# Layer 2 of a graph network: the edges' products in float32r parts, the dense split shared between ScalarE and VectorE

### What is the reference?

```python
h = jnp.maximum(_layernorm(x), 0.0)
xn = _bn(h, g0, be0)
h = _bn(relu(_gcn_conv(xn, src, dst, ew, W1, b1, n)), g1, be1)                       # 128 -> 256
h = _bn(relu(_graph_conv(h, src, dst, ew, Wrel2, brel2, Wroot2, n)), g2, be2)         # 256 -> 256
h = _bn(relu(_graph_conv(h, src, dst, ew, Wrel3, brel3, Wroot3, n)), g3, be3)         # 256 -> 128
return x + h

def _graph_conv(x, src, dst, ew, Wrel, brel, Wroot, n):
    agg = segment_sum(ew[:, None] * x[src], dst, num_segments=n)
    return agg @ Wrel + brel + x @ Wroot
```

### What does the change do?

- The Wrel2 and Wroot2 products of the edge chunks are split as the dense ones were. ScalarE copies the summed messages and the destination features to float32r tops (`sum_top`, `hd_top`), VectorE subtracts for the rests (`sum_rest`, `hd_rest`), and Wrel2 gets its own parts in the fold after layer 1. The edges' source product stays float32.
- The dense tops are cast by ScalarE instead of VectorE, two casts after the relu of unit 2 and two after that of unit 3 of the tile two positions earlier. The rests are written in place over `dn_hi`. The dense products stand two positions behind the load's stage instead of one.
- The edges' destination rows load one chunk earlier; the mask row has its own load and semaphore in the old place. Stream order is now edges, dense, edges' tops and rests of the next chunk.
- `ones`, `zero_row` and `moments` move to shorter-lived allocations.

```diff
-        wparts = [sb(f"wroot2_{n}", [C, 2, H1], FR) for n in ("top", "rest")]
+        wparts = [None, None] + [[sb(f"wroot{n}_{part}", [C, 2, k * C], FR) for part in ("top", "rest")] for n, k in ((2, 2),)]
+        wrel_parts = [sb(f"wrel2_{part}", [C, 2, H1], FR) for part in ("top", "rest")]
...
-            spl = ph.slots("dn_split", NS)
+            tp, spl = ph.slots("dn_top", NS), ph.slots("dn_rest", NS)
             split = n == 2
-            ahead = late + split
+            ahead = late + 2 * split
             hi = ph.sb("dn_hi", [C, NS, kb, W])
             if split:
-                top, rest = (ph.sb(f"dn_{x}", [C, 2, kb, W], FR) for x in ("top", "rest"))
+                top, rest = ph.sb("dn_top", [C, 2, kb, W], FR), hi.bitcast(FR)
+                w_top, w_rest = wparts[n]
...
-                        wait_use(pe, spl[j], i, 2 * kb * CH)
+                        wait_use(pe, spl[j], i, kb * CH)
...
-                            w_top, w_rest = wparts
                             terms = [(a[:, k, mc], b[:, k, cc]) for k in range(kb) for a, b in
-                                     ((w_top, top[:, j % 2]), (w_top, rest[:, j % 2]), (w_rest, top[:, j % 2]))]
+                                     ((w_top, top[:, j % 2]), (w_top, rest[:, j]), (w_rest, top[:, j % 2]))]
...
-                def relu(i, j):
-                    wait_use(act, sto[j], i - 1, 16)
-                    wait_use(act, st[j], i - 1, per)
-                    for u in range(per):
-                        m, c = divmod(u, CH)
+                def relu(u):
+                    m, c = divmod(u, CH)
+                    def evict(i, j):
+                        if u == 0:
+                            wait_use(act, sto[j], i - 1, 16)
+                            wait_use(act, st[j], i - 1, per)
                         wait_use(act, mm[j], i, per, u + 1)
                         act.activation(ho[:, j, m, c * CW:(c + 1) * CW], ps[:, u % 2, 0:CW],
                                        ACT.Relu, bias=bf[:, m:m + 1]).then_inc(rl[j], 1)
-                return NS, [(ahead, relu)], None
+                    return evict
+                def tops(c):
+                    def cast(i, j):
+                        if c == 0:
+                            wait_use(act, got[j], i, 16)
+                        i2, j2 = before(i, j, 2, NS)
+                        wait_use(act, mm[j2], i2, per, per - CH + c + 1)
+                        for k in range(kb):
+                            cc = slice(c * CW, (c + 1) * CW)
+                            act.activation(top[:, j % 2, k, cc], hi[:, j, k, cc], ACT.Copy).then_inc(tp[j], 1)
+                    return cast
+                stages = []
+                for u in range(per):
+                    stages.append((ahead, relu(u)))
+                    if split and u >= per - CH:
+                        stages.append((late, tops(u - per + CH)))
+                return NS, stages, None
             def vector(dve):
                 def statistics(i, j):
@@ -1049,27 +1070,17 @@
                     for j in range(NS):
                         dve.wait_ge(st[j], per * uses(NS, j))
-                return NS, [(ahead + 1, statistics)], end
-            def vector_split(dve):
-                def parts(i, j):
-                    wait_use(dve, got[j], i, 16)
-                    i2, j2 = before(i, j, 2, NS)
-                    wait_use(dve, mm[j2], i2, per)
-                    for u in range(kb * CH):
-                        k, c = divmod(u, CH)
-                        cc = slice(c * CW, (c + 1) * CW)
-                        x_u, top_u = hi[:, j, k, cc], top[:, j % 2, k, cc]
-                        dve.tensor_copy(top_u, x_u).then_inc(spl[j], 1)
-                        wait_use(dve, spl[j], i, 2 * kb * CH, 2 * u + 1)
-                        dve.tensor_tensor(rest[:, j % 2, k, cc], x_u, top_u.bitcast(FP), ALU.subtract).then_inc(spl[j], 1)
-                return NS, [(late, parts)], None
+                def rests(i, j):
+                    for c in range(CH):
+                        for k in range(kb):
+                            cc = slice(c * CW, (c + 1) * CW)
+                            wait_use(dve, tp[j], i, kb * CH, c * kb + k + 1)
+                            dve.tensor_tensor(rest[:, j, k, cc], hi[:, j, k, cc], top[:, j % 2, k, cc].bitcast(FP), ALU.subtract).then_inc(spl[j], 1)
+                return NS, [(ahead + 1, statistics)] + ([(late, rests)] if split else []), end
             work = dict(sync=sync, tensor=tensor, scalar=scalar, vector=vector, late=late)
-            return (dict(vector=vector_split, late=late), work) if split else work
+            return work
...
+                s_top, s_rest, d_top = (ph.sb(f"ed_{x}", [C, kb, CW], FR) for x in ("sum_top", "sum_rest", "hd_top"))
+                d_rest = hd_in.bitcast(FR)
+                s_tp, s_rs, d_tp, d_rs = (ph.slots(f"ed_{x}", slots) for x in ("sum_top", "sum_rest", "hd_top", "hd_rest"))
...
-                    sp.dma_start(mk[:, j, :], by_chunk(r_neg_edge)[k]).then_inc(in_c[j], 16)
+                def load_mask(i, j):
+                    wait_use(sp, mm_d[j], i - 1, mb)
+                    sp.sem_inc(gate_m, 1)
+                    sp.dma_start(mk[:, j, :], by_chunk(r_neg_edge)[i * slots + j]).then_inc(in_m[j], 16)
...
-                stages = [(l_src, load_source), (l_sum, load_rows), (l_dst, load_dst)]
+                stages = [(l_src, load_source), (l_sum, load_rows), (l_dst - (n == 2), load_dst), (l_dst, load_mask)]
...
+                def products(parts, top, rest, k, m):
+                    mc = slice(m * C, (m + 1) * C)
+                    return [(w[:, k, mc], b[:, k, :]) for w, b in ((parts[0], top), (parts[0], rest), (parts[1], top))]
                 def rel(i, j):
                     i1, j1 = before(i, j, 1, slots)
                     for m in range(mb):
                         wait_use(pe, rl_d[j1], i1, mb, m + 1)
                         for k in range(kb):
-                            wait_use(pe, scn[j], i, kb, k + 1)
-                            ins = pe.matmul(ps[:, BD + m, 0:CW], wrel[n][:, k, m * C:(m + 1) * C], se[:, j, k, :],
-                                            start=k == 0, stop=k == kb - 1)
+                            wait_use(pe, s_rs[j], i, kb, k + 1)
+                            for t, (a, b) in enumerate(products(wrel_parts, s_top, s_rest, k, m)):
+                                ins = pe.matmul(ps[:, BD + m, 0:CW], a, b, start=k == 0 and t == 0, stop=k == kb - 1 and t == 2)
...
-                    wait_use(pe, in_c[j], i, 32)
+                    wait_use(pe, in_m[j], i, 16)
+                    wait_use(pe, in_c[j], i, 16)
                     if n == 3:
                         wait_use(pe, scn[j], i, kb)
+                    else:
+                        wait_use(pe, d_rs[j], i, kb)
...
-                        terms = [(wfold[n][:, k, mc], hd_in[:, j, k, :]) for k in range(kb)]
+                        if n == 2:
+                            terms = [x for k in range(kb) for x in products(wparts[2], d_top, d_rest[:, j], k, m)]
+                        else:
+                            terms = [(wfold[n][:, k, mc], hd_in[:, j, k, :]) for k in range(kb)]
...
+                def sum_rest(i, j):
+                    i1, j1 = before(i, j, 1, slots)
+                    wait_use(dve, mm_r[j1], i1, mb)
+                    for k in range(kb):
+                        wait_use(dve, s_tp[j], i, kb, k + 1)
+                        dve.tensor_tensor(s_rest[:, k, :], se[:, j, k, :], s_top[:, k, :].bitcast(FP), ALU.subtract).then_inc(s_rs[j], 1)
+                stages = [(l_rel, sum_rest)] if n == 2 else []
+                stages += [(l_dst, statistics)]
...
-                stages = [(l_dst, table_out(0))] if n < 3 else []
+                def sum_top(i, j):
+                    i1, j1 = before(i, j, 1, slots)
+                    wait_use(act, mm_r[j1], i1, mb)
+                    for k in range(kb):
+                        wait_use(act, scn[j], i, kb, k + 1)
+                        act.activation(s_top[:, k, :], se[:, j, k, :], ACT.Copy).then_inc(s_tp[j], 1)
+                stages = [(l_rel, sum_top), (l_dst, table_out(0))] if n < 3 else []
...
+            def vector_parts(dve):
+                def hd_rest(i, j):
+                    for k in range(kb):
+                        wait_use(dve, d_tp[j], i, kb, k + 1)
+                        dve.tensor_tensor(d_rest[:, j, k, :], hd_in[:, j, k, :], d_top[:, k, :].bitcast(FP), ALU.subtract).then_inc(d_rs[j], 1)
+                return slots, [(l_dst - 1, hd_rest)], None
+            def scalar_parts(act):
+                def hd_top(i, j):
+                    i1, j1 = before(i, j, 1, slots)
+                    wait_use(act, in_c[j], i, 16)
+                    wait_use(act, mm_d[j1], i1, mb)
+                    for k in range(kb):
```

(35 more changed lines are left out.)

### Where does the old version spend its time?

How to read it: one execution, slowest core, us unless ns; L and a number is a source line. 1 busy time by engine, 2 the same in 40 slices (tenths; PEclk the granted TensorE clock), 3 DMA queues, 4 the chain that set the end, 5 groups by cost and what they waited for, 6 DMA issues and landing times. The chain is left out here.

```text
span 3635.6 us, 48909 instructions
## 1 busy us (share of the span) xinstructions
PE 2998.2 (82%) x11465; PEld 1794.4 (49%) x11465; DVE 2400.4 (66%) x5337; ACT 1848.2 (51%) x3090; POOL 1320.4 (36%) x1194
## 2 busy tenths in 40 slices
PE   3666599998998599999999999699999999454543
PEld 2565344544444366666666666344444444333432
DVE  6997487877778688888888888544444444433332
ACT  4998366766666255555555555234444443233331
POOL 1657554554552221112111110132222221166475
PEclk9999799999999799999999999899999999555555
DMA  5998488988887799999999998599999999899997
GB/s 196 345 344 282 163 319 304 332 310 292 308 312 290 200 333 344 345 338 339 338 340 343 344 342 324 177 323 363 356 358 355 353 355 332 303 367 362 382 357 233
DMA packets 351689, 1154.88 MB, mean 318 GB/s; under 512 B 56410, under 2 KB 104051, under 8 KB 301443
## 3 DMA queue, kind: packets, MB, share of 16 engines
q1 hardware_dynamic: 285168, 1075.40, 78.8%
q0 software_dynamic: 62656, 77.70, 11.6%
q10 hardware_dynamic: 3794, 1.03, 0.1%
HBM read 638.65 MB, written 515.28 MB: 317 GB/s over the span
## 5 line engine op out<-in xcount | busy, mean ns | idle before, releaser
L1175 POOL DMA_INDIRECT l_ed_gathered<-agg_rows,pos_cols x392 | 412.1, 1051 | 1490.8 <-PE l_ps L1187 733.2
L1035 ACT ACTIVATE l_dn_ho<-l_ps,bias_fold 128x512 f32<-128x512 f32 x588 | 404.4, 688 | 488.7 <-PE l_ps L1023 488.6
L1046 DVE BATCH_NORM_STATS2 bn_stats_all<-l_dn_ho 128x512 f32 (+1 forms) x588 | 370.9, 679 | 90.1 <-ACT l_dn_ho L1035 90.1
L685 PE MATMUL l_ps<-l_dn_columns,w_fold 128*128 128x512 f32 x784 | 387.6, 620 | 26.7 <-ACT l_dn_ho L720 26.6
L1526 POOL DMA_INDIRECT out<-out_rows_dst,out_cols x196 | 305.0, 1556 | 284.1 <-DMA out<-out_od_ot 183.6
L1023 PE MATMUL l_ps<-l_dn_hi,wroot_fold 128*128 128x512 f32 x784 | 349.5, 598 | 15.9 <-DMA l_dn_hi<-h_dense 15.9
L1547 PE MATMUL out_ps<-ident,out_od_hi 128*128 128x128 f32 x784 | 191.5, 425 | 189.1 <-ACT out_od_hi L1535 189.1
L1023 PE MATMUL l_ps<-l_dn_top,wroot_top 128*128 128x512 f32 x784 | 328.7, 419 | 17.5 <-DVE l_dn_rest L1067 17.5
L1300 DVE BATCH_NORM_STATS2 bn_stats_all<-l_ed_ho 128x512 f32 (+1 forms) x147 | 97.0, 685 | 342.8 <-ACT l_ed_ho L1352 342.7
L798 POOL DMA_INDIRECT l_ed_src_rows<-h_rows,src_cols x196 | 204.1, 1041 | 299.6 <-PE l_ps L880 234.3
L1023 PE MATMUL l_ps<-l_dn_rest,wroot_top 128*128 128x512 f32 x784 | 309.1, 394 | 0.0
(11 more groups left out here) (215 smaller groups left out, 5507.3 us busy)
## 6 DMA issues: line engine op xcount, KB each, us to landing
h_dense<-l_dn_ho SPq DMA_DIRECT2D x196, 1024.0 KB, 10.0
l_dn_hi<-h_dense SPq DMA_DIRECT2D x196, 1024.0 KB, 9.8
l_dn_rows<-h_rows SPq DMA_DIRECT2D x98, 520.0 KB, 6.6
h_rows<-norm_ln_ho SPq DMA_DIRECT2D x97, 520.0 KB, 4.4
h_dst<-l_ed_ho SPq DMA_DIRECT2D x98, 512.0 KB, 5.3
l_ed_hd<-h_dst SPq DMA_DIRECT2D x98, 512.0 KB
h_dense<-l_dn_ho SPq DMA_DIRECT2D x98, 512.0 KB, 9.4
out_od_hi<-h_dense SPq DMA_DIRECT2D x98, 512.0 KB, 14.9
```

Source lines behind the costliest of these rows:

```text
L685: pe.matmul(ps[:, 2 + u % 2, 0:CW], wfold[1][:, 0, m * C:(m + 1) * C], hc[:, j % 2, c * CW:(c + 1) * CW], start=True, stop=True).then_inc( ...
L1035: act.activation(ho[:, j, m, c * CW:(c + 1) * CW], ps[:, u % 2, 0:CW], ACT.Relu, bias=bf[:, m:m + 1]).then_inc(rl[j], 1)
L1046: dve.bn_stats(stats[:, m, (i * NS + j) * CH + c, :], ho[:, j, m, c * CW:(c + 1) * CW]).then_inc(st[j], 1)
L1175: pool.indirect_dma_start(tg[:, j, g, :], None, tab[n - 1][:, :], bass.IndirectOffsetOnAxis(ap=pos_c[:, t:t + 1], axis=0)).then_inc(gat[j] ...
```

### How fast was the old version?

| quantity | before |
|---|---|
| time, median of 3 runs | 3628.05 us (3625.9 to 3629.36) |
| profiled execution, its own time | 3637.41 us |
| its span | 3635.6 us |
| PE busy | 2998.2 us (82%) |
| DVE busy | 2400.4 us (66%) |
| ACT busy | 1848.2 us (51%) |
| POOL busy | 1320.4 us (36%) |
| DMA moved | 1154.88 MB, mean 318 GB/s |
| PE busy tenths, 40 slices | 3666599998998599999999999699999999454543 |
| DVE busy tenths | 6997487877778688888888888544444444433332 |
| ACT busy tenths | 4998366766666255555555555234444443233331 |
| PEclk tenths | 9999799999999799999999999899999999555555 |

### What did the forecast say?

TensorE was taken to set layer 2's time, with ScalarE's order making it wait: 1.4 us saved against about 2.0 waited, +26 us over some 43 chunks, less a few us in the dense-only tail, gave 3646 us, range 3590 to 3682.

### What happened to the run time?

Run time went up by 2.3%.

| | before | after |
|---|---|---|
| time, median | 3631.70 us (3625.9 to 3638.6, 10 runs) | 3713.96 us (3697.8 to 3727.1, 9 runs) |
| ratio, 95% interval | | 1.0227 (1.0205 to 1.0248) |
| span of the profiled execution | 3635.6 us | 3713.7 us |
| layer 2, from the start of layer 1's statistics to that of its own | 1136.8 us | 1223.9 us |
| one chunk with its two tiles, mean in the steady stretch | 21.93 us | 23.93 us |

The change made the kernel 2.3% slower, and all of it lies in layer 2: the two bn_aggr instructions of VectorE that close layers 1 and 2 stand at 1175.3 and 2312.1 us before, at 1166.1 and 2390.0 us after, 87.1 us further apart. The chunk times are distances between ScalarE's evictions of the Wrel2 products (before 1505.72 to 2185.65 us in 31 chunks, after 1511.46 to 2181.55 in 28).

The account below looks back on a forecast made before the run.

Parts of the forecast that it names:

- The direction: Whole kernel: slower, chance 0.56, against 0.32 for faster and 0.12 for within 0.2%.
- VectorE loses eight casts and gains four subtractions, and stays under that: Layer 2, each chunk: VectorE's work stays below the 20.5 us that TensorE would need.
- ScalarE's order: Layer 2, second tile to next relu: ScalarE takes 5.7 us, TensorE holds out 4.1, stalling about 1.6 us a chunk.
- 0.4 us in the edge section: Layer 2, edge section: ScalarE arrives late there too, adding some 0.4 us a chunk by estimate.
- The saving: Layer 2, TensorE: eight float32 products a chunk at 0.86 us become split ones at 0.685, 1.4 us less.
- The forecast's own sum: Layer 2: the 1.4 us saving turns into a wait of about 2.0, +0.6 us for some 43 chunks, +26 us.

### Why was the prediction wrong?

The prediction said 3646 us with 3590 to 3682 as the range, slower by a wait for ScalarE. The direction came out right, the size did not: the time is 3714.0 us, and the larger part comes from a wait that the prediction did not have. The direction was luck, as the fifth point shows.

- **The main cause.** In the changed kernel the edges' source rows and their inverse-degree row come too late. VectorE waited for them 149.0 us of 700 (30.2 before), and TensorE 47.0 us for the destination rests that stand behind in VectorE's order. With nothing changed but these two loads issued one chunk earlier in SyncE's order, the changed kernel took 3619.5 instead of 3714.0 us, both waits were zero, and the clock was back from 0.97 to 1.00. Those 94.5 us are more than the whole loss of 82.3 us.
- **The step that failed.** "VectorE loses eight casts and gains four subtractions, and stays under that": VectorE was judged by its sum, and its busy time did fall, from 175.5 to 151.6 us of 200. The forecast had no term for a wait at VectorE; the measured one kept TensorE idle 47.0 us of 700, 1.6 us a chunk. The new subtractions put VectorE directly ahead of TensorE's edge products, and VectorE already reached the inverse-degree row too early: in the kernel before it waited for it 27 times in 700 us, 1.1 us each, which cost nothing, as TensorE was busy in all 700. What releases an engine had to be followed, not only what it does.
- **ScalarE's order, as predicted, the size too large.** Two PSUM banks, six casts between a relu and the next tile's first: a stall of 1.6 us a chunk plus 0.4 us in the edge section was forecast. The gap measured 1.09 us, and with the loads early the relu is all that TensorE waits for, so the edge section adds nothing. A cast takes 0.52 us in a row, not 0.6, and a relu 0.58, not 0.69: from the first relu's start to TensorE's restart 5.0 us passed (1803.77 to 1808.78), not 5.7, and TensorE bridged 3.9 of them. The second matmul after the gap comes 0.34 us behind the first instead of 0.23, so the stall costs 1.20 us. With the source rows early and two of the casts on VectorE 0.17 us of it were left, and a chunk fell from 21.80 to 20.76 us: 1.04 us. The Trainium skill, "Perfetto Trace Analysis", section "Optimizing Scalar/DVE Operations", says that the latency shown for such an operation overlaps the next one in its write-acknowledgement half. The trace agrees in kind: a cast's record is 0.62 us long, and the next starts after 0.52.
- **The saving.** 1.4 us a chunk was forecast for eight products in float32r parts; with the loads early and two casts a chunk moved to VectorE the kernel took 3571.1 us, TensorE was busy in all of 200 us, and a chunk took 21.93 - 20.76 = 1.17 us less than before the change. The edge section itself, up to the second matmul of the next tile, was 1.33 us shorter (9.83 us from 1799.81 us, against 11.16 from 1803.10 us before); the rest is the 0.17 us of the stall that were left.
- **The forecast's own sum, measured.** The changed kernel with the loads early has just what the prediction described, a saving and a stall that nearly cancel, and took 3619.5 us, 0.9974 of the kernel before. A chunk took 21.80 us against 21.93: without the wait that the forecast lacked, the change comes out slightly faster. So two sizes in the forecast's sum were off as well (1.33 saved and 1.20 lost a chunk, where 1.4 and 2.0 were forecast), and its "slower" came true only by a wait that it did not contain.

How the loss adds up: a chunk took 23.93 us, with the loads early 21.80. Of the 2.13 us between them TensorE's wait for the rests is 1.6 (47.0 us in 29 chunks). The rest, 0.5 us, is busy time of TensorE, 21.4 us a chunk (626.23 us of 700) against 20.9 (670.77 us of 700); it goes with the lower clock, below.

Why the wait feeds on itself is argued from the timeline, not shown by a run. From a chunk's mask product to the end of the second tile after it TensorE takes 21.3 us (1814.18 to 1835.43); SyncE issues the inverse-degree row 2.0 us later (1837.44); it lands 11.3 us after that in the median; VectorE then needs 11.0 us to the destination rests, which the mask product two chunks on waits for. That is 45.6 us for two chunks, 22.8 a chunk, above the 21.80 of the kernel with the loads early; landings of up to 17.0 us and the clock would have to make up the rest to 23.93.

What stays open is which parts of the change are needed for it. In the kernel before, the dense products one position further behind left the time at 3629.0 us and VectorE without a wait for these rows; together with VectorE's edge work ahead of its dense casts the wait was 75.7 us of 700, but the time 3630.0 us; the destination rows loaded a chunk early alone gave 3631.1 us. So the order of VectorE's work brings the wait, given the distance; that it costs time only once edge products depend on the destination rests fits all of these runs, and was not tried alone. Nor were the dense tops cast by ScalarE, or the earlier destination rows together with the distance.

### What carries over to other kernels?

When a change lets an engine run freer of TensorE, or puts its result directly ahead of TensorE, read the waits of that engine before the change, even those that cost nothing: a load that lands 1.1 us late each time, unnoticed behind a full TensorE, is a load without any lead. After a change of lags, list for each load what its issue waits for and when it is used, and give it a whole position more where its buffer allows; here one lag was worth 94.5 us. And judge a second edit only once the first bottleneck is gone: moving two casts a chunk from ScalarE to VectorE made the kernel 24 us slower with the rows late and 48 us faster with them early.

### What did the hardware show that was not expected?

**The clock adds to a long wait.** In the changed kernel a long wait of TensorE costs more than its own length. Windows of the changed kernel around one (us from and to, length, then busy us of PE, PEld, DVE, ACT and POOL, the granted clock, DMA share, GB/s):

```profile
1545.00:1550.00 5.00, 2.13 (x12) 1.55 (x10) 5.00 (x9) 4.64 (x9) 0.00 (x0) 1.00 1.01 403
1550.00:1555.00 5.00, 4.07 (x9) 2.16 (x9) 5.00 (x10) 0.73 (x2) 0.00 (x0) 0.52 0.96 324
1555.00:1560.00 5.00, 5.00 (x19) 3.52 (x20) 3.00 (x6) 2.04 (x4) 0.83 (x1) 0.80 0.83 284
1560.00:1565.00 5.00, 5.00 (x24) 4.10 (x23) 4.97 (x7) 3.87 (x6) 3.63 (x4) 1.00 0.84 300
```

Timeline of TensorE there:

```profile
1550.93 0.60 PE L1261 MATMUL l_ps<-l_ed_mask,ones_row 1*128 1x512 bf16 x1 [3.80 <-DVE l_ed_hd L1408]
...
1552.48 0.63 PE L1268 MATMUL l_ps<-l_ed_hd_top,wroot_rest 128*128 128x512 f32 x1
1552.91 0.63 PE L1268 MATMUL l_ps<-l_ed_hd_top,wroot_top 128*128 128x512 f32 x1
...
1557.32 0.60 PE L1282 MATMUL l_ps<-ident,l_ed_rel 128*128 128x128 f32 x4
```

After an idle of 3.80 us the granted clock was 0.52, the lower level of 1.2 GHz, and matmuls came 0.43 us apart instead of 0.23, until about 1557. The destination products took 6.4 us (1550.93 to 1557.32) where they took 3.7 elsewhere (1814.18 to 1817.90): 2.7 us on top of the 3.80. The stall of 1.09 us a chunk alone did not lower it: with the loads early the clock was 1.00 with that stall in place. The Trainium skill, "TensorE: Matmul & The Clock Gate", section "Part 1: The HAM clock gate (the "warmup" mystery)", says that a hardware monitor sets the clock by how busy the array is, to one of these two levels; by that rule, the trace agrees.

**The same row landed twice as fast from another place in the queue.** In the changed kernel the inverse-degree row (256 KB) was issued 1.8 us behind a 1 MB load (1812.00) and 1.2 us behind a 1 MB store:

```profile
DMA to landing us min/median/max: 9.9/11.3/17.0
```

With its load one chunk earlier in the order it was issued 7.4 us behind such a load (1808.19 and 1815.60):

```profile
DMA to landing us min/median/max: 4.0/5.4/8.2
```

With two casts moved to VectorE as well it was issued 7.5 us behind such a load (1800.15 and 1807.65) and took 7.5 us in the median. So the place in the queue goes with most of the difference, but not all of it, and no run changed that place alone. A load's lead has to be counted with the landing time measured at its own place in the queue.
